# Two-layer graph network: graph 0's first product issued earlier, two fp32 products for split ones, and the reverse for layer 1's M

### What is the reference?

```python
# layer 0, per graph: x is 128 x 256, A = adj is 128 x 128
Xw = X @ Wv + bv; sj = Xw @ aw[:d, 0]; si = Xw @ aw[d:, 0]
T = A * exp(leaky_relu(sj[None, :] + si[:, None] + ab, 0.2)); T = T / (T.sum(-1) + 1e-12)
H = X @ Wk[0] + bk[0] + (T @ X) @ Wk[1] + bk[1] + (T @ T @ X) @ Wk[2] + bk[2]
x1 = layernorm(X + relu(H))
# layer 1
q = x1 @ Wq.T + bq; k = x1 @ Wk.T + bk; v = x1 @ Wv.T + bv
w = A * exp(q @ k.T); w = w / w.sum(-1)
out = layernorm(x1 + w @ v)
```

### What does the change do?

`z_(0)` and `z_(1)` come right behind the score products, and the later warm-up is cut from 8 to 2 products and follows them. `Wv0t` is loaded ahead of `columns`; `score_bias` follows `score_weights`, and its second part is a step of its own, `c_product`. The x part of u of graphs 0 and 1 is a plain fp32 product, so it needs no low parts of `Wk[1]` and x. M of layer 1 becomes a split product of high and low parts of Wq and Wk, which ScalarE (`high_qk`) and VectorE (`low_qk`) write; it moves behind `u(1)`. The step lists of all engines are reordered, also in the later stages.

```diff
-WARM_UP, WARM_UP_LATER = 6, 8
+WARM_UP, WARM_UP_LATER = 6, 2
...
+        wq_hi, wq_lo = (sb(n, [128, C, D], F32R) for n in ("wq_hi", "wq_lo"))
+        wk_hi, wk_lo = (sb(n, [128, C, D + 2], F32R) for n in ("wk_hi", "wk_lo"))
...
-        c_setup = xg_bank[:, 2 * REPEAT:2 * REPEAT + 1]
+        c_setup = vo_banks[:, 1, D + 2:D + 3]
...
+            sp.dma_start(wv0t_raw[:], Wv0t).then_inc(ld_wv0t, 16)
             sp.dma_start(cols[:], columns).then_inc(ld_cols, 16)
-            sp.dma_start(wv0t_raw[:], Wv0t).then_inc(ld_wv0t, 16)
...
-            low_x(1); low_w(0); low_first_x(1); rstd1_(0); low_x(3); rstd1_(1); w(1); rstd1_(2); low_wt(0)
...
+            low_w(0); low_first_x(1); low_x(1); low_x(3); rstd1_(0); low_v_weights(1); rstd1_(1); w(1)
...
+            def high_qk(k):
+
+                if k == 0:
+                    act.wait_ge(ld_wq, 16)
+                    nc.scalar.copy(wq_hi[:], wq1_raw[:]).then_inc(wqk_hi_set, 1)
+                else:
+                    act.wait_ge(ld_wk, 16)
+                    act.wait_ge(bk_set, 1)
+                    nc.scalar.copy(wk_hi[:], wk1_raw[:]).then_inc(wqk_hi_set, 1)
...
-            high_w(2); high_w(1); high_x(1); high_first_x(0); high_first_x(1); leaky_(0); e(0); high_z(0)
-            high_z(1); high_w(0); high_z(2); high_z(3); t_rows_(0); high_t(0); leaky_(1); e(1); high_u(0)
-            t_rows_(1); high_u(1); h_bias(0); high_t(1); high_x(2); h_bias(1); high_m(); high_u(2)
...
+            high_first_x(0); high_w(2); high_z(0); high_w(1); leaky_(0); e(0); high_z(1); high_qk(0)
+            t_rows_(0); high_qk(1); high_t(0); leaky_(1); high_z(2); high_u(0); e(1); high_first_x(1)
+            high_w(0); high_u(1); high_z(3); t_rows_(1); h_bias(0); high_x(1); h_bias(1); high_m()
+            high_t(1); high_x(2); high_x(3); high_u(2); high_u(3); h_bias(2); h_bias(3); high_z(4)
...
+            def low_qk(k):
+
+                dve.wait_ge(wqk_hi_set, k + 1)
+                raw, hi, lo = ((wq1_raw, wq_hi, wq_lo), (wk1_raw, wk_hi, wk_lo))[k]
+                nc.vector.tensor_tensor(lo[:], raw[:], hi[:].bitcast(F32), ALU.subtract).then_inc(wqk_lo_set[k], 1)
...
-            score_columns(); low_w(2); score_constants(); s_columns(0); s_columns(1); low_w(1)
-            low_first_x(0); s_columns(2); s_columns(3); alpha_(0); row_sum_eps_(0); row_inv_(0); low_z(0)
-            low_z(1); low_z(2); low_z(3); low_t(0); split_biases(); alpha_(1); row_sum_eps_(1); row_inv_(1)
-            low_u(0); low_u(1); low_t(1); low_x(2); y1_(0); stats1_(0); attention_columns(); y1_(1)
...
+            score_columns(); score_constants(); s_columns(0); low_z(0); s_columns(1); low_w(2); low_w(1)
+            alpha_(0); row_sum_eps_(0); row_inv_(0); low_z(1); low_first_x(0); s_columns(2); s_columns(3)
+            low_qk(0); low_t(0); low_qk(1); split_biases(); low_u(0); alpha_(1); row_sum_eps_(1)
+            row_inv_(1); low_z(2); low_z(3); low_u(1); low_t(1); y1_(0); low_x(2); attention_columns()
...
                 pe.wait_ge(ld_cols, 16)
                 for o in range(C):
-                    mm(s_bias, cols[:, o, 2:3].to_broadcast([128, 128]), aw[o], start=(o == 0), stop=(o == C - 1))
+                    last = mm(s_bias, cols[:, o, 2:3].to_broadcast([128, 128]), aw[o], start=(o == 0), stop=(o == C - 1))
+                last.then_inc(s_bias_mm, 1)
+
+            def c_product():
+
+                pe.wait_ge(ld_cols, 16)
                 for o in range(C):
                     last = mm(c_setup, cols[:, o, 3:4].to_broadcast([128, 128]), cols[:, o, 4:5],
                               start=(o == 0), stop=(o == C - 1))
-                last.then_inc(s_bias_mm, 1)
+                last.then_inc(c_mm, 1)
 
             def m_products():
 
-                pe.wait_ge(ld_wq, 16)
                 pe.wait_ge(ld_wk, 16)
-                pe.wait_ge(bk_set, 1)
+                wait_for(pe, wqk_lo_set, 0)
+                wait_for(pe, wqk_lo_set, 1)
                 for c in range(C):
-                    for o in range(C):
-                        mm(m_setup[:, c], wq1_raw[:, o, c * 128:(c + 1) * 128], wk1_raw[:, o], start=(o == 0),
-                           stop=(o == C - 1), skip_group_check=True)
+                    part = slice(c * 128, (c + 1) * 128)
+                    split_product(m_setup[:, c], [(wq_hi[:, o, part], wq_lo[:, o, part]) for o in range(C)],
+                                  [(wk_hi[:, o], wk_lo[:, o]) for o in range(C)], True, True)
 
...
             def u_x(g):
 
-                if g == 0:
-                    pe.wait_ge(w_lo_set[1], 1)
+                pe.wait_ge(z_lo_set, g + 1)
                 if g < PG:
-                    pe.wait_ge(first_xt_lo_set[g], 1)
-                pe.wait_ge(z_lo_set, g + 1)
+                    pe.wait_ge(ld_w[1], 16)
+                    pe.wait_ge(first_xt_loaded[g], 16)
+                    for c in range(C):
+                        mm(u_of(g), xt_in[:, 0, g, c], wk0_raw[:, 1, c], start=(c == 0), stop=False, skip_group_check=True)
+                    return
+                pe.wait_ge(w_lo_set[1], 1)
                 if g >= PG:
                     pe.wait_ge(xt_lo_set[g // PG], 1)
                 split_product(u_of(g), xt_of(g), weights(D, 2 * D), True, False)
...
+                if g < PG:
+                    pe.wait_ge(first_xt_lo_set[g], 1)
...
-            score_bias(); score_weights(); warm_up_later(); z_(0); z_(1); z_(2); spread_s(0); z_(3)
-            m_products(); t_transposes(0); spread_s(1); u_x(0); u_x(1); u(0); u(1); u_x(2); bias_product()
-            t_transposes(1); u_x(3); h_x(0); h(0); h_x(1); h(1); u(2); u(3); z_(4); z_(5); h_x(2); h_x(3)
-            h(2); x1_transposes(0); spread_s(2); h(3); z_(6); z_(7); g_(0); t_transposes(2); u_x(4); u_x(5)
...
+            score_weights(); score_bias(); z_(0); z_(1); warm_up_later(); spread_s(0); u_x(0); z_(2); z_(3)
+            c_product(); t_transposes(0); u_x(1); spread_s(1); u(0); u(1); m_products(); bias_product()
+            t_transposes(1); h_x(0); h(0); h_x(1); h(1); u_x(2); u(2); u_x(3); u(3); z_(4); z_(5); h_x(2)
...
```

More of the change, by code:

```diff
@@ L225, in two_layer_graph_kernel @@
             sem(n) for n in ("x1t_mm", "x1t_hi_set", "x1t_lo_set", "g_mm", "g_hi_set", "g_lo_set"))
+        c_mm = sem("c_mm")
+        wqk_hi_set, wqk_lo_set = sem("wqk_hi_set"), [sem(f"wqk_lo_set{k}") for k in range(2)]
         e_c_set, last_g_mm, last_g_hi_set = (sem(n) for n in ("e_c_set", "last_g_mm", "last_g_hi_set"))
@@ L360, in rstd2_ @@
                                         ALU.pow).then_inc(rstd2_set, 1)
-            low_x(1); low_w(0); low_first_x(1); rstd1_(0); low_x(3); rstd1_(1); w(1); rstd1_(2); low_wt(0)
[L364 to L367, removed]
+            low_w(0); low_first_x(1); low_x(1); low_x(3); rstd1_(0); low_v_weights(1); rstd1_(1); w(1)
+            rstd1_(2); low_wt(0); low_wt(1); x1_bv_(0); x1_bv_(1); x1_bv_(2); x1_bv_(3); x1_bv_(4)
+            x1_bv_(5); rstd2_(0); rstd2_(1); rstd1_(3); w(3); low_wt(2); low_wt(3); w(4); w(5); low_wt(4)
+            low_wt(5); x1_bv_(6); x1_bv_(7); rstd2_(2); w(6); w(7); rstd2_(3); rstd2_(4); rstd2_(5)
+            rstd2_(6); rstd2_(7)
         @block.scalar
         def _(act):
+            def high_qk(k):
[6 more added lines that the diff above has]
+                    nc.scalar.copy(wk_hi[:], wk1_raw[:]).then_inc(wqk_hi_set, 1)
             def high_first_x(g):
@@ L501, in y_out_ @@
                                      scale=rstd2[:, p, i:i + 1]).then_inc(y_out_set[g], 1)
-            high_w(2); high_w(1); high_x(1); high_first_x(0); high_first_x(1); leaky_(0); e(0); high_z(0)
-            high_z(1); high_w(0); high_z(2); high_z(3); t_rows_(0); high_t(0); leaky_(1); e(1); high_u(0)
-            t_rows_(1); high_u(1); h_bias(0); high_t(1); high_x(2); h_bias(1); high_m(); high_u(2)
-            high_u(3); h_bias(2); h_bias(3); high_x(3); high_z(4); high_z(5); high_v_weights(0)
@@ L508, in _ @@
[L508 to L512, removed]
@@ L513, in _ @@
-            e_score_(4); e_score_(5); high_v(5); high_wt(4); high_wt(5); high_last_g(0); high_last_g(1)
-            copy_last_v(6); e_score_(6); e_score_(7); y_out_(0); y_out_(2); copy_last_v(7); y_out_(3)
-            y_out_(4)
+            high_first_x(0); high_w(2); high_z(0); high_w(1); leaky_(0); e(0); high_z(1); high_qk(0)
+            t_rows_(0); high_qk(1); high_t(0); leaky_(1); high_z(2); high_u(0); e(1); high_first_x(1)
+            high_w(0); high_u(1); high_z(3); t_rows_(1); h_bias(0); high_x(1); h_bias(1); high_m()
@@ new lines, in _ @@
+            high_t(1); high_x(2); high_x(3); high_u(2); high_u(3); h_bias(2); h_bias(3); high_z(4)
+            high_v_weights(0); high_v_weights(1); high_z(5); high_x1t(0); leaky_(2); e(2); t_rows_(2)
+            high_t(2); high_g(0); high_z(6); x1_(3); high_u(4); high_z(7); high_u(5); leaky_(3); e(3)
+            h_bias(4); high_v(0); high_x1t(1); t_rows_(3); h_bias(5); e_score_(0); e_score_(1); high_v(1)
```

(43 more changed lines are left out.)

### Where does the old version spend its time?

How to read it: one execution, slowest core, us unless ns; L and a number is a source line. 1 busy time by engine, 2 the same in 40 slices (tenths; PEclk the granted TensorE clock), 3 DMA queues, 4 the chain that set the end, 5 groups by cost and what they waited for, 6 DMA issues and landing times.

```text
span 65.6 us, 1277 instructions; the slowest of 8 cores (64.0 to 65.6 us)
## 1 busy us (share of the span) xinstructions
PE 58.3 (89%) x385; PEld 52.1 (79%) x385; DVE 47.3 (72%) x193; ACT 37.2 (57%) x108; POOL 25.2 (38%) x46
## 2 busy tenths in 40 slices
PE   4998999999999999999999999999999999984000
PEld 1498638889999999999999999999998898951000
DVE  2100006779595799999897879999999799988950
ACT  0000297299759547994689957780067883474500
POOL 6000000707400004800600204999796992377340
PEclk9999999999999999999999999999999999999995
DMA  0789999999996000000000000000000000005353
GB/s 0 25 213 284 214 270 324 279 317 318 352 329 212 16 0 5 5 0 0 0 0 10 0 0 0 0 0 0 0 0 0 10 0 5 0 0 179 137 197 126
DMA packets 5328, 6.28 MB, mean 96 GB/s; under 512 B 679, under 2 KB 3914, under 8 KB 5322
## 3 DMA queue, kind: packets, MB, share of 16 engines
q1 hardware_dynamic: 5322, 6.20, 32.5%
HBM read 5.15 MB, written 1.05 MB: 95 GB/s over the span
## 4 chain that ended last, share of the span: by engine, by line
PE 80%; DMA 6%; DVE 4%; POOL 2%; issue 1%; ACT 1%; POOLq 1%; SPq 1%; DVEq 0%
PE layer L807 37%; PE vo_banks L807 9%; PE xg_bank L807 8%; DMA wv0t_raw<-in_Wv0t 6%; PE layer L880 5%; PE layer L822 4%; PE sp_bank L839 3%; PE vo_banks L860 3%; PE xg_bank L957 2%; PE sp_bank L905 1%; DVE y L743 1%; DVE stats L750 1%; PE vo_banks L865 1%; PE sp_bank L807 1%; PE sp_bank L898 1%
## 5 line engine op out<-in xcount | busy, mean ns | idle before, releaser
L807 PE MATMUL layer<-w_hi,xt_hi 128*128 128x256 f32 (+1 forms) x40 | 11.7, 293 | 0.0
L807 PE MATMUL layer<-w_hi,xt_lo 128*128 128x256 f32 (+1 forms) x40 | 11.3, 283 | 0.0
L807 PE MATMUL layer<-w_lo,xt_hi 128*128 128x256 f32 (+1 forms) x40 | 11.3, 282 | 0.0
L340 POOL TENSOR_TENSOR rstd<-var_eps,minus_half 128x2 f32<-128x2 f32 x4 | 3.2, 812 | 14.4 <-DVE var_eps L663 14.4
L807 PEld LDWEIGHTS layer<-w_hi,xt_hi 128*128 128x128 f32 x40 | 7.6, 189 | 0.2
L807 PEld LDWEIGHTS layer<-w_lo,xt_hi 128*128 128x128 f32 x40 | 7.6, 189 | 0.0
L807 PEld LDWEIGHTS layer<-w_hi,xt_lo 128*128 128x128 f32 x40 | 7.6, 189 | 0.0
L319 POOL TENSOR_TENSOR xt_lo<-xt_in,xt_hi 128x512 fp32r<-128x512 f32 x2 | 2.7, 1348 | 10.4 <-ACT xt_hi L394 10.4
L822 PE MATMUL layer<-ones_bf 128*128 128x512 bf16 x14 | 5.6, 569 | 0.9 <-DVE ones_bf L519 0.9
L335 POOL TENSOR_TENSOR x_in<-x,bv_all 128x256 f32<-128x256 f32 x8 | 5.8, 737 | 0.0
L382 ACT ACT_TABLE_LOAD x1 | 1.3, 1283 | 7.8 <-DVE w_raw L532 7.8
(11 more groups left out here) (173 smaller groups left out, 189.4 us busy)
## 6 DMA issues: line engine op xcount, KB each, us to landing
x_in<-in_x SPq DMA_DIRECT2D x4, 256.0 KB, 7.6
out<-y SPq DMA_DIRECT2D x8, 128.0 KB, 1.8
wk_raw<-in_Wk SPq DMA_DIRECT2D x3, 256.0 KB, 6.8
xt_in<-in_xt SPq DMA_DIRECT2D x3, 256.0 KB, 7.4
adj_in<-in_adj SPq DMA_DIRECT2D x4, 128.0 KB, 7.0
adjt_in<-in_adjt SPq DMA_DIRECT2D x4, 128.0 KB, 7.3
wv0t_raw<-in_Wv0t SPq DMA_DIRECT2D x1, 256.0 KB, 4.1
w_raw<-in_Wk SPq DMA_DIRECT2D x1, 256.0 KB, 4.5
```

The lines of the kernel that those rows point to most:

```text
L340: nc.gpsimd.tensor_tensor(rstd1[:, p], var_eps1[:, p], minus_half[:], ALU.pow).then_inc(rstd1_set, 1)
L807: last = mm(to, s, m, start=start and n == 0, stop=stop and n == len(terms) - 1, skip_group_check=True)
```

### How fast was the old version?

| what | value |
|---|---|
| time, median of 3 runs | 68.2 us (67.82 to 68.21) |
| time of the profiled execution | 67.81 us |
| its span on the slowest core (all cores 64.0 to 65.6) | 65.6 us |
| TensorE products busy | 58.3 us, 89% of the span |
| VectorE, ScalarE, GpSimd busy | 47.3, 37.2, 25.2 us |
| chain that ended last, by engine | PE 80%, DMA 6%, DVE 4% |

### What was predicted before the run?

TensorE was taken to bound the kernel, running without a break from 5.44 to 55.29 us. The terms -2.15 + 0.85 + 0.45 + 0.4 + 0.32 - 0.31 + 0.3 gave -0.14, so 68.0 us, between 66.8 and 69.2.

### Faster or slower?

Faster: a run takes 1.4% less time than it did.

The kernel after took 67.08 us, the median of 4 runs (66.73 to 67.31), against 68.12 us before (median of 4 runs beside them). The ratio is 0.9855, with a 95% interval of 0.9813 to 0.9896: about 1.0 us or 1.45% faster. Ratios, and core times taken over several executions, leave out the runs in which a core was disturbed, and medians do not, so the two can differ, most for the kernel with eight warm-ups put back.

The account below looks back on a forecast made before the run.

Parts of the forecast that it names:

- z starts 2.15 us earlier, at 8.0 us: Start of graph 0's z: from 10.15 to 8.0 us, through removed warm-ups, an earlier Wv0t load and the bias moved behind.
- z of graph 0 at the lower level, +0.85 us: Graph 0's z: TensorE's lower level lasts into it, so four passes at 0.22 us cost about twice that, +0.85 us.
- Two warm-ups +0.45: Ahead of pair 0's chain: two warm-up products still stand there and cost 0.45 us.
- the constant's product +0.4: The constant's product now falls inside TensorE's busy stretch, costing an estimated 0.4 us.
- The plain u costs 0.16 us more for each graph: U products of two graphs: plain takes 0.87 us against 0.71 for split, +0.32 us for both graphs.
- M gains 0.31 us: M on TensorE: goes from 1.74 us to twelve products of 0.12 us, 1.43 us in all, -0.31 us.
- A gap of 0.3 us at pair 1's transposes: Ahead of pair 1's transposes: less TensorE work stands between while ScalarE has casts to do, a gap put at 0.3 us.

### Why the change made it faster by 1.0 us, and where the forecast of 0.2 us went short

The forecast was 68.0 us, 0.2 us below the 68.2 us then known, from a sum of -0.14 us; the time came to 67.08 us, 1.0 us faster. The direction was right and the time lay in the range, but the size was too small. The sign was in part luck: the sum came near to nothing from terms of up to 2 us, and several of these were off by 0.5 us or more. A gain of over 1%, which came, had a chance of 0.34, and a time within 1% had 0.37.

**The main cause.** The time is that of the slowest of eight cores, and the cores differed by when they got through the first 20 us. Over 19 executions of the kernel before that ran beside the experiments (median 67.8 us), the median core took 64.45 us and the slowest 65.5 us; after, over 4 executions, 64.43 and 64.8 us. The median core gained nothing and the slowest 0.7 us; in the two profiled executions the slowest went from 65.6 to 64.5 us. There the last core to reach the long run of split products, which all cores take at the same length, reached it at 20.46 us before and at 18.59 after, and 0.77 us came back behind that point. Two parts of the change do most of this, and each undone alone takes more than half of the gain:

- The eight warm-ups ahead of z held z back, most on a core where TensorE's clock rose late from the lower of its two levels: in the profiled execution of before they took 2.67 us on the slowest core and 1.75 us at the upper level on others. With 2 instead of 8 warm-ups in the otherwise unchanged old kernel, the time fell to 0.990 of before; the slowest core went from 65.5 to 64.9 us and the median core stayed (64.35). With the 8 put ahead of z again in the new kernel, the ratio rose from 0.9855 to 0.998, and there the median core lost too (64.95 against 64.43 us), though the eight ran at the upper level on seven of eight cores.
- The plain u of graph 0 (its x part) needs only raw loads and no low parts, so it runs while TensorE waits for x of pair 1, which landed at 9.74 to 10.92 us before and at 9.82 to 10.72 after. With that one step moved behind z of graph 3, TensorE idled 1.45 us for the load on one core whose trace was read, the median core took 65.0 us and the ratio rose from 0.9855 to 0.9935.

The two gains are not to be added. Without the warm-ups z comes early and meets the wait for the load; the plain u uses that wait. With the old u and M (u split and behind z, M plain), nothing was left (1.005).

**The steps of the prediction, one by one.**

- *z starts 2.15 us earlier, at 8.0 us.* Too small for the core it was read from: that core started z at 10.15 us before and at 6.25 after, 3.9 us earlier, and the eight cores started it at 5.84 to 7.32 us. Most of the miss is the load of Wv0t: on this core it landed at 5.30 us before, 4.1 us after its issue, and at 3.34 after, 2.6 us after its issue, where only the 0.38 us of the issue ahead had been counted. The score weights and the bias took 2.08 and 0.99 us there, as read (2.05 and 1.06), and 1.16 and 0.61 us on the slowest core after. On six of the eight cores z now waits 0.34 to 1.51 us for the load of graph 0's x, a wait in no term.
- *Taken from one core.* The 10.15 us was the slowest core's. The other cores of the old kernel started z at 7.68 to 8.47 us, and the same term was worth 0.5 to 2.2 us on them, core by core. This term failed most: too small by 1.7 us on its own core, and the sum mixed it, which only the slowest core has in full, with terms that all cores pay.
- *z of graph 0 at the lower level, +0.85 us.* It hardly came. The first two z took 1.98 to 2.35 us on the seven cores where they ran in one piece, against 1.90 at the upper level: 0.45 us on one core and under 0.2 on the others.
- *Two warm-ups +0.45 and the constant's product +0.4.* About right as durations, 0.43 to 0.60 us and 0.34 us. As a price the two warm-ups were too dear: in the new kernel with eight ahead of z and none behind it, TensorE waited 0.45 to 0.48 us at their place for VectorE's scores, so there they delay next to nothing.
- *The plain u costs 0.16 us more for each graph.* True of the instructions (0.87 against 0.71 us), wrong as a price for graph 0: it stands in a wait. That wait for the load of pair 1 (0.60 us even with u in it, on the profiled core) was in no term.
- *M gains 0.31 us.* Right on TensorE: twelve products in 1.44 us from 15.22 to 16.66 us, against 1.74. No gain of it showed in time: with M plain again the ratio was 0.9845 against 0.9855, each known to about 0.004. The two casts on ScalarE and the subtractions on VectorE fell away with it, and so did TensorE's wait of 0.24 us at pair 1's transposes; that these cancel the longer M was not tried apart.
- *A gap of 0.3 us at pair 1's transposes.* Right: 0.24 us, ended by ScalarE's scaling of alpha.

What stays open: why the clock rises late on one core and early on another in the same execution; what the split u costs beyond its place (with the old u and M and u behind z the median core took 65.4 us, with only the place changed 65.0); and the new order of loads, the place of the score bias and the reordered step lists, which were not tried alone in the new kernel. One of these has a slow core of its own: before, the core with the second longest span, 65.3 us, had ScalarE's cast of `Wk[0]`, whose load landed at 14.14 us, ahead of pair 0's transposes in its list, and that cast now comes later. Behind the start of the run of 57 products, the 0.77 us that the chain is longer than before is all but accounted for by the u products that moved there (0.71 us).

### What carries over to other kernels?

Where the time is that of the slowest core, read the list of cores before pricing a change, and price each term on a slow core and on a typical one: what only late cores pay (a late clock, a late load) can be worth more than the work that all do. Warm-up products ahead of the first useful one are dear on a core whose clock rises late: z itself, run at the lower level behind two warm-ups of 0.85 us, cost 0.7 us more there, where eight warm-ups had taken 2.67. Put the products that need raw loads alone into the wait for the next load: here that place was worth 0.8% of the time, and the cheaper form of M nothing that showed.

### What did the runs show of the hardware that was not expected?

- TensorE's level differs between the cores of one execution. With Wv0t loaded first in the old kernel, eight warm-ups took 3.44 us on core 3 and 1.91 us on core 6, while the granted clock read 1.00 on both; on each, TensorE had just run six warm-ups and the score products. The spans were 66.1 and 64.3 us, 2.8% apart. The Trainium skill, TensorE: Matmul & The Clock Gate, part 1 on the clock gate, says that how many products run cold differs from run to run of the same kernel; this trace agrees, and shows it between cores of one run. The same section puts the penalty of the ramp below 1% of a typical kernel's span; here it is 2.8% between cores, so for this short kernel the measurement decides.
- ScalarE's table load moved from 7.77 us on the slowest core (6.38 to 7.77 over the eight) to 0.74 us with the order of its list. ScalarE's first instructions, before and then after:

```profile
7.77 1.28 ACT L382 ACT_TABLE_LOAD   x1 [7.77 <-DVE w_raw L532]
9.06 0.62 ACT L382 CAST w_hi<-w_raw 128x516 fp32r<-128x516 f32 x1
```

```profile
0.74 1.28 ACT L388 ACT_TABLE_LOAD   x1 [0.74 <-PEq L1092]
6.00 0.41 ACT L388 CAST xt_hi<-xt_in 128x256 fp32r<-128x256 f32 x1 [3.98 <-DMA xt_in<-in_xt]
```

  Before, the list's first step waits for two semaphores, and the load stands behind the wait and delays the first cast by 1.28 us; after, it waits for one, and the load runs in the idle start. That the number of waits is the reason, and what the move is worth alone, was not tried. The Trainium skill, ScalarE: Activation LUTs, section on what ACT_TABLE_LOAD costs, gives 1283 ns for the load itself, which is the 1.28 us here.
- The order of two load issues changed the spread of Wv0t's time from issue to landing, though a load of 6 KB was all that changed places with it: 2.6 to 4.1 us over the eight cores before, with columns issued first, and 2.6 to 3.1 after, with Wv0t first (2.6 to 3.4 with that order in the old kernel). In the old kernel this order alone made it slower (1.012): columns, which the score bias needs, came later, that product started at 3.59 to 4.39 us instead of 3.46, and the clock rose late on seven of eight cores. That the later start is why the clock rose late was not tried.
